# Leaving out thirty identity products from the last expert stage of an eight-core transformer kernel

## The chip, the cores and the metric

The kernel runs on all 8 cores of one Trainium2 chip. Every core does the same program on its own eighth of the batch (8 sequences of 64 positions, 128 features). The metric is the device time of the slowest core in microseconds (us); lower is better.

## The reference, cut to what matters

Four layers follow one another. Each adds a gated cross attention with a context and then a gated mixture of experts to `x`. The change touches the last step only, the experts of layer 3, for half of a core's rows:

```python
h_norm = layer_norm(h, rn_g, rn_b)
g = softmax(einsum('bsd,ed->bse', h_norm, router_w))
top2_w, top2_idx = top_k(g, 2)
top2_w = top2_w / (sum(top2_w) + EPS_GATE)
hid = einsum('bsd,edh->bseh', h, w1)              # 4 experts, 256 wide each
hid = relu(layer_norm(hid, ln_g, ln_b))
expert_out = einsum('bseh,ehd->bsed', hid, w2)
out = sum(top2 of expert_out * top2_w)
x = x + tanh(g_ffn[3]) * layer_norm(out, on_g, on_b)
```

## The kernel before, in words

A core has 512 rows, in 4 tiles of 128 rows. Two tiles make a group, so every phase (A0, F0, A1, F1, A2, F2, A3, F3: attention and experts of the layers) runs twice, for group 0 and group 1. The order of the pieces on each engine is written out by hand in one list per engine (for TensorE, `TENSOR_ORDER`), so that one group's attention lies beside the other group's experts. The last piece, F3.1 (phase F3, group 1), has nothing beside it: after attention A3.1 has ended there is no other work left on the chip.

F3.1 goes like this. VectorE and GpSimd normalise the rows (`expert_yt`, L623; GpSimd's `power`, L640, makes the factor). TensorE turns the two tiles (L665), ScalarE takes them out of PSUM (L678), TensorE multiplies by the router (L1949) and then does `up(0)` and `up(1)` (L1923): for each tile the hidden layer of all four experts, two products of 512 columns. ScalarE sums the squares of the hidden values (L1990), VectorE adds epsilon (L2034), GpSimd makes the factor (L640), VectorE scales the hidden layer into `z` (`normed`, L2040), first for tile 0, then for tile 1. Only when both are done can TensorE turn `z` back (L1967, eight chunks `q`), with ScalarE's relu behind each chunk (L2008); each pair of chunks is an expert, whose down products (L1978) VectorE mixes with its weight (L2051, L2053). A norm (L2083 to L2099), its factor on GpSimd, and the store to memory end the kernel.

`idle_matmuls(n)` multiplies the identity by itself `n` times into PSUM bank `CB`, which nobody reads afterwards. In F3.1 it stands at two places: 10 products ahead of the wait for the rows, and 20 behind `up(1)`, ahead of the wait for `z`. In the profile each float32 product is two records of TensorE, so thirty products are 60 records of L1929.

Of the kernel before, what the change touches and what calls it, by code (L numbers as in the profile page):

```python
# [16 lines left out]
P = 128  # L17
# [194 lines left out]
CA, CB, CC, CD = 4, 5, 6, 7  # L212
# [449 lines left out]
def turn_rows(nc, K, bank, source):  # L662

    for i in range(TG):
        last = nc.tensor.transpose(bank[:, i * P:(i + 1) * P], source[:, i, :], K.ident[:, :])  # L665
    return last
# [845 lines left out]
def turn(p, g):  # L1512

    return EXPERT.index(p) * GROUPS + g
# [401 lines left out]
def l3_experts_tensor(nc, pe, K, g):  # L1916
    p = F3
    V, L, yT = K.v[p], K.ln[p], K.yT_f[turn(p, g) % 2]
    mm, bank = nc.tensor.matmul, K.bank

    def up(i):
        for x in range(2):
            mm(bank[H3_BANKS[i][x]], yT[:, i * P:(i + 1) * P],  # L1923
               K.w1[:, 2 * x:2 * x + 2, :].rearrange("p e h -> p (e h)"), start=True, stop=True).then_inc(K.gu_psum.sem, 1)

    def idle_matmuls(n):

        for _ in range(n):
            mm(bank[CB][:, 0:P], K.ident[:, :], K.ident[:, :], start=True, stop=True)  # L1929

    if g == 0:
        yield
        pe.wait_ge(K.c_ready.sem, K.c_ready.ended(F2, 1))
        pe.wait_ge(K.w3_steps, W3_PREPARED)
        mm(bank[R_BANK][:, 0:E3], K.rn_b[:, :], K.rcol[F3], start=True, stop=True).then_inc(K.bias3_psum, 1)
    yield
    if g:
        idle_matmuls(10)
        pe.wait_ge(L.x_done.sem, L.x_done.ended(F3, 0))
    else:  # L1940
        pe.wait_ge(K.bias3_steps, 2)
    pe.wait_ge(L.y_ready.sem, L.y_ready.value(p, g, 1))
    turn_rows(nc, K, bank[R_BANK], L.yt).then_inc(L.yT_psum.sem, 1)
    yield
    pe.wait_ge(L.yT_ready.sem, L.yT_ready.value(p, g, 1))
    if g == 0:
        pe.wait_ge(K.prod_made.sem, K.prod_made.ended(F2, 1))
    for i in range(TG):
        last = mm(bank[R_BANK][:, i * E3:(i + 1) * E3], yT[:, i * P:(i + 1) * P], K.rcol[p], start=True, stop=True)  # L1949
    last.then_inc(K.logits_psum.sem, 1)  # L1950
    up(0)
    yield
    if g == 0:
        pe.wait_ge(L.x_done.sem, L.x_done.ended(F2, 1))
    pe.wait_ge(K.route_steps.sem, K.route_steps.value(p, g, 1))
    up(1)
    if g:
        idle_matmuls(20)
    for q in range(Q3 + 2):
        if q < Q3:  # L1960
            yield
            if q == 0:
                pe.wait_ge(K.z_ready.sem, K.z_ready.value(p, g, TG))
            if q >= 2:
                pe.wait_ge(K.hid_ready.sem, K.hid_ready.value(p, g, q - 1))
            for i in range(TG):
                last = nc.tensor.transpose(bank[T3_BANKS[q % 2]][:, i * P:(i + 1) * P], V.z[:, i, q * P:(q + 1) * P],  # L1967
                                           K.ident[:, :])
            last.then_inc(K.zT_psum.sem, 1)
        if q >= 3 and q % 2:  # L1970
            e = (q - 3) // 2
            yield
            pe.wait_ge(K.hid_ready.sem, K.hid_ready.value(p, g, 2 * e + 2))
            if e >= 2:
                pe.wait_ge(K.mix_steps.sem, K.mix_steps.value(p, g, e - 1))
            for i in range(TG):
                for c in range(2):
                    last = mm(bank[D3_BANKS[e % 2]][:, i * D:(i + 1) * D], V.hid[(2 * e + c) % 4][:, i * P:(i + 1) * P],  # L1978
                              K.w2[:, 2 * e + c, :], start=c == 0, stop=c == 1)
            last.then_inc(K.down_done.sem, 1)  # L1980
# [299 lines left out]
def tensor_program(nc, pe, K):  # L2280
    programs = {"keysA0": small_context_tensor(nc, pe, K, A0), "keysA1": small_context_tensor(nc, pe, K, A1),
                "keysA2": l2_context_tensor(nc, pe, K), "keysA3": l3_context_tensor(nc, pe, K)}
    for p, g, stage in STAGES:
        if p in (A0, A1):
            programs[stage] = small_tensor(nc, pe, K, p, g)
        elif p in (A2, A3):
            programs[stage] = (l2_tensor if p == A2 else l3_tensor)(nc, pe, K, g)
        elif p in CHUNKS:
            programs["front" + stage] = experts_front_tensor(nc, pe, K, p, g)
            programs["up" + stage] = experts_up_tensor(nc, pe, K, p, g)  # L2290
            programs["down" + stage] = experts_down_tensor(nc, pe, K, p, g)
        else:
            programs[stage] = l3_experts_tensor(nc, pe, K, g)
    in_turn(TENSOR_ORDER, programs)
# [75 lines left out]
```

## Time and profile before

| | before |
|---|---|
| median of 3 runs | 285.68 us (285.03, 285.68, 286.69) |
| the profiled execution's own time | 284.04 us |
| span of its slowest core, core 0 | 282.3 us |
| spans of the cores | 278.8 to 282.3 us (core 7: 282.2, core 2: 281.9) |
| mean granted TensorE clock | 0.964 to 0.978 |

The span runs from the first to the last instruction of a core; 1.7 us of the execution's own time lie around it. The granted clock is a share of 2.4 GHz: at 0.50 TensorE runs at its lower level, 1.2 GHz.

### The profile page before, as it was taken

Reading aid. Unit: us, or ns where it says so; the run is one execution under the profiler, and the core shown is the slowest. Engines: PE = TensorE matmul, PEld = TensorE weight load, DVE = VectorE, ACT = ScalarE, POOL = GpSimd, SP = SyncE. Lnnn points to the kernel's source line nnn. Section 1 sums busy time; section 2 is a strip of 40 time slices with the busy share of each in tenths; the row PEclk is TensorE's granted clock in tenths of the full one; section 3 lists DMA queues with packets and bytes.
Section 4 is the critical chain, followed back from the end, with each engine's and each line's share of the span. In section 5 each row is a group of like instructions: output and inputs, shape, how many; then the busy total and the mean of one; then the engine's idle time right before and its main releaser. Section 6 shows DMA issues by size and latency. Waiting matters only on the chain.

```text
span 282.3 us, 5049 instructions; the slowest of 8 cores (278.8 to 282.3 us)
## 1 busy us (share of the span) xinstructions
PE 242.6 (86%) x1802; PEld 184.8 (65%) x1802; DVE 201.0 (71%) x654; ACT 113.1 (40%) x265; POOL 109.1 (39%) x163
## 2 busy tenths in 40 slices
PE   0698878999998999799999999999489996887972
PEld 0345664788857888488887787788346763755761
DVE  7609659989987768767888897666556777695274
ACT  2265744543225413335234441544245527540450
POOL 3258035059238840074502663702226245013201
PEclk9999999999999999999999999999979999798898
DMA  5993000299538000691005000000000000000000
GB/s 133 248 363 132 3 0 0 70 227 293 222 99 201 4 0 1 180 330 44 0 1 151 3 0 0 0 2 2 0 2 2 0 1 2 1 0 21 0 0 19
DMA packets 6088, 19.47 MB, mean 69 GB/s; under 512 B 1600, under 2 KB 2544, under 8 KB 5680
## 3 DMA queue, kind: packets, MB, share of 16 engines
q1 hardware_dynamic: 6064, 19.16, 23.1%
q8 instruction: 14, 0.23, 0.3%
q14 instruction: 10, 0.08, 0.1%
HBM read 18.81 MB, written 0.34 MB: 68 GB/s over the span
## 4 chain that ended last, share of the span: by engine, by line
PE 52%; DVE 16%; issue 11%; DMA 8%; POOL 6%; ACT 4%; SPq 1%; POOLq 0%; DVEq 0%
PE ps L1615 11%; PE ps L1598 8%; PE ps L1599 7%; DMA work<-c_scratch 4%; DMA rows<-in_rows 2%; DVE expert_yt L623 2%; PE ps L1923 2%; PE ps L665 2%; PE ps L1978 2%; DVE work L1704 2%; POOL work L1687 2%; PE ps L823 1%; POOL attn L786 1%; PE ps L814 1%; DVE work L1697 1%
## 5 line engine op out<-in xcount | busy, mean ns | idle before, releaser
L1687 POOL TENSOR_TENSOR work<-work 128x256 f32<-128x256 f32 x64 | 46.3, 742 | 42.3 <-DMA work<-c_scratch 24.9
L1658 ACT ACTIVATE work<-ps 128x256 f32<-128x256 f32 x88 | 32.8, 383 | 46.3 <-PE ps L1599 46.2
L1697 DVE SCALAR_TENSOR_TENSOR work<-work,ps 128x256 f32<-128x256 f32 x88 | 36.4, 414 | 19.1 <-ACT work L1658 18.8
L1615 PE MATMUL ps<-work,raw 128*128 128x256 f32 x176 | 46.0, 385 | 2.1 <-POOL work L1687 2.1
L1598 PE MATMUL ps<-yT_expert,raw 128*128 128x256 f32 x144 | 44.9, 393 | 0.6 <-ACT vd L1237 0.5
L1599 PE MATMUL ps<-yT_expert,raw 128*128 128x256 f32 x144 | 43.3, 383 | 0.0
L1704 DVE SCALAR_TENSOR_TENSOR work<-work,ps 128x256 f32<-128x256 f32 x88 | 36.6, 416 | 1.7
L1615 PEld LDWEIGHTS ps<-work,raw 128*128 128x128 f32 x176 | 31.4, 190 | 7.3 <-POOL work L1687 2.7
L1599 PEld LDWEIGHTS ps<-yT_expert,raw 128*128 128x128 f32 x144 | 27.7, 192 | 3.8
L1598 PEld LDWEIGHTS ps<-yT_expert,raw 128*128 128x128 f32 x144 | 24.7, 191 | 6.3 <-DVE work L1704 2.4
L786 POOL TENSOR_TENSOR attn<-kT,diag 128x512 f32<-128x512 f32 x16 | 16.3, 1042 | 19.4 <-PE ps L806 14.5
L640 POOL TENSOR_TENSOR raw<-raw,minus_half 128x4 f32<-128x4 f32 (+2 forms) x7 | 7.2, 1021 | 33.5 <-DVE raw L2088 22.1
L640 POOL TENSOR_TENSOR expert_rstd<-expert_rstd,minus_half 128x2 f32<-128x2 f32 x10 | 7.0, 704 | 27.7 <-DVE expert_rstd L617 27.1
L1679 POOL TENSOR_TENSOR work<-yT_expert,work 128x256 f32<-128x256 f32 x16 | 11.9, 757 | 14.5 <-ACT work L1648 13.4
L929 DVE TENSOR_REDUCE attn<-ps 128x16 f32<-128x1024 f32 x8 | 9.8, 1219 | 9.1 <-PE ps L806 9.1
L640 POOL TENSOR_TENSOR attention_rstd<-attention_rstd,minus_half 128x2 f32<-128x2 f32 x8 | 5.8, 722 | 20.2 <-DVE attention_rstd L617 20.1
L881 ACT ACTIVATE attn<-attn 128x1024 f32<-128x1024 f32 x8 | 8.4, 1056 | 9.8 <-DVE attn L941 5.3
L2008 ACT ACTIVATE raw<-ps,cols 128x256 f32<-128x256 f32 x16 | 8.4, 560 | 9.5 <-PE ps L1967 9.2
L886 ACT ACTIVATE attn<-ps 128x1024 f32<-128x1024 f32 x8 | 8.2, 1025 | 9.6 <-PE ps L814 9.6
L814 PE MATMUL ps<-ident,attn 128*128 128x128 f32 x64 | 8.6, 277 | 2.1 <-ACT attn L881 2.1
L1967 PE MATMUL ps<-ident,raw 128*128 128x128 f32 x32 | 6.4, 313 | 4.4 <-DVE raw L2040 3.9
L1598 PE MATMUL ps<-work,raw 128*128 128x256 f32 x32 | 9.9, 391 | 0.2
(239 smaller groups left out, 452.7 us busy)
## 6 DMA issues: line engine op xcount, KB each, us to landing
work<-c_scratch SPq DMA_DIRECT2D x16, 256.0 KB, 6.2
raw<-in_experts SPq DMA_DIRECT2D x3, 1152.0 KB, 14.2
raw<-in_experts SPq DMA_DIRECT2D x4, 768.0 KB, 10.7
work<-c_scratch SPq DMA_DIRECT2D x4, 512.0 KB, 6.2
raw<-in_experts SPq DMA_DIRECT2D x2, 960.0 KB, 13.8
w_x<-in_w_x SPq DMA_DIRECT2D x1, 896.0 KB, 16.5
w_c<-in_w_c SPq DMA_DIRECT2D x1, 576.0 KB, 9.5
raw<-in_experts_up SPq DMA_DIRECT2D x1, 512.0 KB, 12.5
```

What stands on the lines that cost most here:

```text
L640: pool.tensor_tensor(out, source, K.minus_half[:, 0:source.shape[1]], ALU.pow).then_inc(ready, 1)
L786: last = pool.tensor_tensor(V.kbd[i][:, y, :, :], K.kT[p][:, t, y, :].unsqueeze(1).to_broadcast([P, HP, SEQ]), K.diag[:, :].unsqueeze(2).t ...
L814: last = nc.tensor.transpose(bank[PT_SMALL[i][j // 4]][:, (j % 4) * P:(j % 4 + 1) * P], pr[:, j * P:(j + 1) * P], K.ident[:, :])
L929: dve.tensor_reduce(mx, scores_of(i), axis=AX.X, op=ALU.max).then_inc(steps.sem, steps.one())
L1598: mm(bank[:, 0:GC], weight(K, p, j, 0), moving, start=True, stop=True)
L1599: mm(bank[:, GC:2 * GC], weight(K, p, j, 1), moving, start=True, stop=True).then_inc(K.gu_psum.sem, 1)
L1615: nc.tensor.matmul(d_bank[:, 0:GC], weight(K, p, j, 2), V.prod[chunk_number(p, g, j) % PRODS], start=j == 0, stop=j == J - 1).then_inc(K.d ...
L1658: act.activation(V.th[n % 3], K.bank[up_bank(p, g, j)][:, 0:GC], ACT.Tanh, scale=0.5).then_inc(K.th_ready.sem, 1)
L1679: pool.tensor_tensor(V.yc[r % YCS], yT[:, :], V.c[:, r, :], ALU.mult).then_inc(K.yc_made.sem, 1)
L1687: pool.tensor_tensor(prod, prod, V.c[:, r, :], ALU.mult).then_inc(K.hid_made.sem, 1)
L1697: dve.scalar_tensor_tensor(out=V.gate[n % 2], in0=V.th[n % 3], scalar=1.0, in1=bank[:, 0:GC], op0=ALU.add, op1=ALU.mult).then_inc(K.gate_m ...
L1704: dve.scalar_tensor_tensor(out=V.prod[n % PRODS], in0=V.gate[n % 2], scalar=0.5, in1=bank[:, GC:2 * GC], op0=ALU.mult, op1=ALU.mult).then_ ...
```

## The change

Both calls and the helper are left out. Nothing else is edited; the names and the waits stay.

```diff
-    def idle_matmuls(n):
-
-        for _ in range(n):
-            mm(bank[CB][:, 0:P], K.ident[:, :], K.ident[:, :], start=True, stop=True)
-
@@
     yield
     if g:
-        idle_matmuls(10)
         pe.wait_ge(L.x_done.sem, L.x_done.ended(F3, 0))
@@
     up(1)
-    if g:
-        idle_matmuls(20)
     for q in range(Q3 + 2):
```

On TensorE this is the end of the program; the lines of the edited function move up by 5 to 8 (L1929 is gone, L1949 is now L1943, L1967 is L1959, L1978 is L1970).

```order
 L1314 MATMUL ps<-ident,attn 128x128
 L1319 MATMUL ps<-w_x,attn 128x128
-L1929 MATMUL ps<-ident 128x128 x10
-L665 MATMUL ps<-ident,expert_yt 128x128 x2
-L1949 MATMUL ps<-router,yT_expert 128x4 x2
+L665 MATMUL ps<-ident,expert_yt 128x128 x2
+L1943 MATMUL ps<-router,yT_expert 128x4 x2
 L1923 MATMUL ps<-raw,yT_expert 128x512 x4
-L1929 MATMUL ps<-ident 128x128 x20
```

Behind the last product of the attention (L1319) now come the turns of the rows at once, and behind `up(1)` comes the first turn of `z`. No instruction changes its place among those that stay.

## Rows read from the trace of the kernel before

**Rows 1.** The page: the span, and the granted clock in 40 equal slices.

```profile
span 282.3 us, 5049 instructions; the slowest of 8 cores (278.8 to 282.3 us)
PEclk9999999999999999999999999999979999798898
```

**Rows 2.** The chain that ended last, from 248 us on: start, length, what.

```profile
257.00 0.61 DVE expert_yt L623 x2
...
259.24 3.45 PE ps L1923 x4
262.69 0.02 issue
262.71 1.58 ACT raw L1990 x8
...
267.42 1.01 POOL raw L640
```

**Rows 3.** Timeline of core 0 in F3.1: start, length, engine, operation, [idle before <-releaser].

```profile
254.14 0.49 PE L1319 MATMUL ps<-w_x,attn 128*128 128x128 f32 x2 [0.37 <-ACT attn L1384]
...
254.46 2.40 PE L1929 MATMUL ps<-ident 128*128 128x128 f32 x20
...
257.75 0.41 PE L665 MATMUL ps<-ident,expert_yt 128*128 128x128 f32 x2 [0.89 <-DVE expert_yt L623]
...
258.63 0.61 PE L1949 MATMUL ps<-router,yT_expert 128*128 128x4 f32 x4 [0.47 <-ACT yT_expert L678]
...
259.10 5.38 PE L1923 MATMUL ps<-raw,yT_expert 128*128 128x512 f32 x8
...
264.31 4.63 PE L1929 MATMUL ps<-ident 128*128 128x128 f32 x40
...
270.18 0.66 PE L1967 MATMUL ps<-ident,raw 128*128 128x128 f32 x4 [1.24 <-DVE raw L2040]
...
272.00 1.06 PE L1978 MATMUL ps<-raw 128*128 128x128 f32 x8
...
272.89 0.60 PE L1967 MATMUL ps<-ident,raw 128*128 128x128 f32 x4
...
273.33 1.06 PE L1978 MATMUL ps<-raw 128*128 128x128 f32 x8
...
274.66 2.21 PE L1978 MATMUL ps<-raw 128*128 128x128 f32 x16
```

**Rows 4.** Stretches of core 0: PE, PEld, DVE, ACT, POOL busy, then PEclk.

```profile
259.31:262.73 3.42, 3.42 (x5) 1.36 (x5) 0.68 (x4) 0.02 (x1) 0.11 (x1) 0.50 0.02 5
264.31:270.18 5.87, 4.63 (x42) 4.44 (x40) 3.62 (x11) 1.65 (x9) 2.02 (x2) 1.00 0.00 0
270.18:276.87 6.69, 6.23 (x48) 5.36 (x48) 3.91 (x22) 4.08 (x8) 0.00 (x0) 1.00 0.00 0
```

**Rows 5.** Core 3 at the start of F2.1: three stretches, then its timeline of PE.

```profile
197.33:199.37 2.04, 0.00 (x0) 0.00 (x0) 1.74 (x10) 0.00 (x0) 0.51 (x1) 1.00 0.00 0
199.37:202.78 3.41, 1.88 (x8) 1.52 (x9) 1.62 (x8) 0.38 (x1) 1.62 (x3) 0.50 0.00 0
202.78:206.20 3.42, 3.42 (x11) 2.41 (x10) 1.97 (x15) 1.05 (x3) 0.00 (x0) 0.50 0.01 2
...
200.34 0.69 PE L665 MATMUL ps<-ident,expert_yt 128*128 128x128 f32 x2 [3.01 <-DVE expert_yt L623]
201.59 0.99 PE L1546 MATMUL ps<-router,yT_expert 128*128 128x8 f32 x4 [0.56 <-ACT yT_expert L678]
202.43 0.67 PE L665 MATMUL ps<-ident,attention_yt 128*128 128x128 f32 x2
```

**Rows 6.** The same place on core 0, timeline of PE.

```profile
202.81 0.44 PE L665 MATMUL ps<-ident,expert_yt 128*128 128x128 f32 x2 [3.01 <-DVE expert_yt L623]
203.81 0.58 PE L1546 MATMUL ps<-router,yT_expert 128*128 128x8 f32 x4 [0.56 <-ACT yT_expert L678]
```

**Rows 7.** Core 0 in F3.0: a stretch, then its timeline of PE.

```profile
242.25:245.66 3.41, 3.41 (x16) 3.41 (x17) 1.89 (x12) 2.41 (x6) 0.00 (x0) 0.50 0.00 0
...
242.74 1.91 PE L1978 MATMUL ps<-raw 128*128 128x128 f32 x8
244.44 1.06 PE L1967 MATMUL ps<-ident,raw 128*128 128x128 f32 x4
245.29 1.23 PE L1978 MATMUL ps<-raw 128*128 128x128 f32 x8
```

**Rows 8.** VectorE's scaling and ScalarE's squares in both groups: ns min/median/max.

```profile
L2040 DVE TENSOR_SCALAR raw<-ps,raw x16: 474/477/485, 235.7 to 269.6; 128x256 f32<-128x256 f32 x16
...
L1990 ACT ACTIVATE raw<-ps x16: 376/384/396, 232.8 to 265.6; 128x256 f32<-128x256 f32 x16
```

## The prediction, made before the changed kernel ran

> **What bounds the kernel now.** I read the page first. Its row of the granted clock stands at nine tenths or more for most of the span and dips in the last quarter [rows 1], so TensorE's clock is worth following there. Then I took the chain that ended last over the last 30 us. It shows F3.1 as one string without a second piece of work beside it: normed rows, the turns, the `up(0)` products for 3.45 us, ScalarE's squares, GpSimd's power, VectorE's scaling, and then the same power and scaling for the second tile [rows 2]. Whatever is late in this string is late at the end.
>
> The timeline of core 0 shows where TensorE waits in it [rows 3]. Its last identity record of the first ten ends at 256.86, and the turns of the rows start at 257.75, released by VectorE. So the ten delay nobody: there are 0.89 us between. The forty records of the other twenty run from 264.31 to 268.94, and the turns of `z` start at 270.18, again released by VectorE, after 1.24 us of waiting. They delay nobody either. As work they cost nothing, and taken by themselves they can give nothing back.
>
> What they do is fill two gaps of TensorE: 254.63 to 257.75 and 264.31 to 270.18 [rows 3]. The reader is to look at the clock of the stretches. Over the second gap it is 1.00 with the products in it, and it stays 1.00 to the last product at 276.87 [rows 4]. Over `up(0)` and `up(1)` it is 0.50 from 259.31 to 262.73, although the ten were there [rows 4]. The first ten thus do not keep the clock up for `up`, in this execution. The trace has the answer to what a bare gap does as well. At the start of F2.1 TensorE sat 3.01 us without work. On core 3 the clock fell to 0.50 at 199.37, after 2.04 us of the gap, and came back only at 206.20 [rows 5].
>
> **Part one: the ten products.** Without them the gap from the last attention product to the turns is some 3.1 us, as long as the 3.01 us before F2.1 [rows 3, 5]. I take it that the clock is already low at 257.75. The fall that came at 259.31 just comes sooner; the work that follows lengthens by this much:
> - The turns to the router: on core 3 at the low clock 200.34 to 201.59 is 1.25 us; on core 0 at full clock, same code, 202.81 to 203.81 is 1.00 us [rows 5, 6]. Plus 0.25 us.
> - The router's four records to the next product: low 201.59 to 202.43 is 0.84 us [rows 5], in F3.1 at full clock 258.63 to 259.10 is 0.47 us [rows 3]. Plus 0.37 us.
> - `up(0)` already runs almost wholly at the low clock, so it only starts 0.62 us later and costs nothing more as long as the clock comes back where it did.
> Sum of part one: 0.6 us. It lies on the path, since ScalarE's squares wait for `up(0)` [rows 2]. Bounds: 0 if the clock is still full until 259, 1.0 if a late return also slows `up(1)` enough to hold the second tile's squares.
>
> **Part two: the twenty products.** The gap is now 264.3 to 270.2, 5.87 us of nothing on TensorE [rows 4]. That is nearly twice the gap in which core 3 fell to 0.50. I take it as given that the turns of `z` begin at the low clock, at about 270.8. What is open is how long it lasts. Two rows bound it. In F3.0 a low stretch lasted 3.41 us, and TensorE was busy through all of it [rows 7]. On core 3 it lasted 6.83 us: 0.97 us before the work came back and 5.86 us behind; TensorE was busy for 1.88 us of the first 3.41 us and all through the rest [rows 5]. The start of the `z` part is like the latter. Four turns, a wait for ScalarE, two turns, a wait, and only then dense work from 272.00, 1.82 us after the first turn [rows 3]. The gap here is longer than core 3's, so the fall may lie further ahead of the first turn. I take 5.5 us of low clock from the first turn on.
>
> The price, in two pieces:
> - The first piece, from the first turn to the first down product, is partly waiting. Four turns with nothing between take 0.85 us low (244.44 to 245.29) [rows 7] and 0.44 us full (272.89 to 273.33) [rows 3]. Plus 0.4 us; this piece is then 2.2 us long.
> - The rest is bound by TensorE: it is busy for 6.23 of 6.69 us [rows 4]. An expert's eight down records and four turns take 2.55 us low (242.74 to 245.29) [rows 7] against 1.33 us full (272.00 to 273.33) [rows 3]. In the remaining 5.5 - 2.2 = 3.3 us of low clock it does what takes 3.3 x 1.33 / 2.55 = 1.7 us at full clock. Plus 1.6 us.
> Sum of part two: 2.0 us. Nothing hides it. VectorE's mixing waits for each expert's products, and the norm and the store wait for the last.
>
> **What could come back.** If the identity products had slowed their neighbours, there would be a gain. VectorE's scaling takes 474 to 485 ns in all 16 of its calls, eight of them in group 0 without such products, and ScalarE's squares 376 to 396 ns in all 16 [rows 8]. So I put this at nothing.
>
> **Sum.** 0.6 + 0.4 + 1.6 = 2.6 us, on each of the slow cores, which have the same stage. Against the profiled execution, 284.04 + 2.6 = 286.6 us. That execution is 1.6 us faster than the median of the three runs, so on the median it is 285.68 + 2.6 = 288.3 us, 0.9% slower.
>
> **A rule weighed.** The `z` part is half turns; if TensorE's turns did not help to bring the clock back, the low clock would last longer. In F3.0 the stretch 242.25 to 245.66 holds four turns between two sets of down products, and the clock came back at its end [rows 7]. The Trainium skill says, in "TensorE: Matmul & The Clock Gate", section "Part 4: PE-mode transpose", that a transpose does not count as activity for the clock the way other products do. By the row the sum is 2.6 us. By the page's rule it would be the long case below, 4.2 us. The same page, in the section "Why this matters for your kernels", warns against long idle gaps between bursts, which drop the clock to its lower level; by that rule both gaps cost, and the trace agrees [rows 5].
>
> **The rivals.**
> - *A short low stretch.* The clock is back 3.41 us after it fell, as in F3.0 [rows 7], say 2.1 us after the first turn. Then only the scattered start is slowed: 0.6 + 0.4 = 1.0 us, 286.7 us. For it: the low stretches over `up` and in F3.0 are this long [rows 4, 7]. Against it: they were filled with dense work, and core 3's, with a thin start, was not [rows 5]. 0.16.
> - *A long one.* The low clock comes back one more such stretch later, as it would if turns did not help, 8.9 us from the first turn. Past the first 2.2 us, 6.7 us low do 3.5 us of work: plus 3.2. Sum 0.6 + 0.4 + 3.2 = 4.2 us, 289.9 us. Against it: TensorE is without a pause from the first down product on. 0.08.
> - *No change.* The clock holds through the gaps or falls outside the waited-for part, and the products were idle in fact: 285.7 us. Against it stands the fall in a gap of 3.01 us [rows 5]. 0.09.
> - *Faster.* The fall of the clock moves from 259.31 to before the turns, and its return moves with it, so that `up(0)` runs at full clock. The low stretch over `up` is 3.42 us long [rows 4]; at full clock the same records need half, so this gives back 1.7 us, less 0.25 for the turns: -1.45 us, 284.2 us, if the `z` part costs nothing. It decides as soon as the `z` part costs less than 1.45 us. For it: the low stretch does shift. Against it: the clock came back in this trace only behind dense work, and ahead of `up(0)` there is none. 0.05.
>
> **How the numbers follow.** The forecast has 0.62, with its own range of 287.1 to 289.2 us (low clock for 3.4 to 7 us from the first turn, which is 0.6 to 2.3 us for the second piece, and part one 0.4 to 0.8 us). A change of 0.5%, 1.4 us, is about what a measurement of this kernel can tell from none. Slower by more than that: the forecast, the long case and a little of the short one, 0.72. Within it: the short case mostly and no change, 0.23. Faster: 0.05. The range from 286.5 to 289.6 us takes in the short case and most of the long one; it leaves out no change, faster and the far end of the long case, under 0.2.
>
> **What would show it.** In the changed kernel's trace the granted clock is 0.50 when the first L665 of F3.1 starts; `up(0)` starts about 0.6 us later after those turns than before; the clock falls a second time between `up(1)` and the turns of `z`, and is 0.50 through the first expert's down products, whose eight records take about 1.7 us from start to start instead of 0.89. From the first turn of `z` to the last product it takes 8.7 us, not 6.7. VectorE, ScalarE and GpSimd keep their times per instruction. I am wrong if the clock stays at 1.00 through the gap, or if it is back before the first down product.

## The result and the profile after

The changed kernel takes 288.55 us (median of 15 runs) against 285.68 us (15 runs of the kernel before on the same chip). The ratio is 1.0091, with a 95% interval from 1.0066 to 1.0116, so it is slower by 0.9%; one run of 306.93 us was disturbed and is left out of the ratio. The forecast was 288.3 us.

The profiled execution of the changed kernel took 287.33 us; its slowest core is core 3, with a span of 285.6 us. The page shows the clock lower at the very end than before [rows 1]:

```profile
span 285.6 us, 4929 instructions; the slowest of 8 cores (281.3 to 285.6 us)
PEclk9999999999999999999999999999879999795768
```

The timeline of core 0 is the one to lay beside [rows 3]. Columns: start, length, engine, line, operation, [idle before <-releaser]. L1943 is the router, L1923 `up`, L1959 the turns of `z`, L1970 the down products.

```profile
255.44 0.66 PE L665 MATMUL ps<-ident,expert_yt 128*128 128x128 f32 x2 [3.12 <-DVE expert_yt L623]
256.57 1.01 PE L1943 MATMUL ps<-router,yT_expert 128*128 128x4 f32 x4 [0.47 <-ACT yT_expert L678]
257.44 5.13 PE L1923 MATMUL ps<-raw,yT_expert 128*128 128x512 f32 x8
268.36 1.12 PE L1959 MATMUL ps<-ident,raw 128*128 128x128 f32 x4 [5.78 <-DVE raw L2032]
269.70 1.14 PE L1959 MATMUL ps<-ident,raw 128*128 128x128 f32 x4 [0.23 <-ACT raw L2000]
270.64 1.92 PE L1970 MATMUL ps<-raw 128*128 128x128 f32 x8
272.35 1.06 PE L1959 MATMUL ps<-ident,raw 128*128 128x128 f32 x4
273.20 1.46 PE L1970 MATMUL ps<-raw 128*128 128x128 f32 x8
274.49 0.60 PE L1959 MATMUL ps<-ident,raw 128*128 128x128 f32 x4
274.93 2.21 PE L1970 MATMUL ps<-raw 128*128 128x128 f32 x16
```

The waits of 3.12 and 5.78 us are the two gaps, now open, and VectorE ends them, as before. The first down products start 1.71 us ahead of the next turns (270.64 to 272.35), against 0.89 us in [rows 3]. The last sixteen take their old 2.21 us. The stretches of core 0 give the reason (PE, PEld, DVE, ACT, POOL busy, then PEclk), to be read beside [rows 4]:

```profile
255.44:260.37 4.93, 4.45 (x10) 2.51 (x11) 1.52 (x6) 0.38 (x1) 1.37 (x2) 0.50 0.00 0
260.37:262.60 2.23, 2.20 (x5) 0.66 (x4) 0.11 (x1) 1.68 (x9) 0.00 (x0) 1.00 0.00 0
262.60:268.36 5.76, 0.00 (x1) 0.01 (x1) 3.52 (x11) 1.57 (x8) 2.02 (x2) 0.90 0.00 0
268.36:274.03 5.67, 5.44 (x24) 4.88 (x25) 2.68 (x18) 3.05 (x6) 0.00 (x0) 0.50 0.02 3
274.03:277.15 3.12, 3.11 (x26) 2.73 (x24) 1.22 (x4) 1.03 (x3) 0.00 (x0) 1.00 0.00 0
```

The clock is at its lower level when the rows are turned, comes back within `up`, falls again in the second gap, and stays low for 5.67 us from the first turn of `z`. The slowest core, core 3, shows a variant: low through nearly all of `up`, then again.

```profile
258.29:266.45 8.16, 7.68 (x14) 3.64 (x14) 1.68 (x7) 2.06 (x10) 1.86 (x3) 0.50 0.00 0
266.45:271.68 5.23, 0.58 (x3) 0.01 (x1) 3.55 (x10) 1.57 (x8) 1.51 (x2) 0.83 0.00 0
271.68:276.69 5.01, 4.78 (x21) 4.21 (x22) 2.68 (x18) 2.40 (x5) 0.00 (x0) 0.50 0.01 3
```

VectorE and ScalarE keep their times, as against [rows 8]:

```profile
L2032 DVE TENSOR_SCALAR raw<-ps,raw x16: 475/476/485, 236.4 to 271.1; 128x256 f32<-128x256 f32 x16
...
L1982 ACT ACTIVATE raw<-ps x16: 376/385/398, 233.5 to 268.2; 128x256 f32<-128x256 f32 x16
```

### The profile page after: what moved, and what is told of

Same layout as the page of the kernel before. It is cut to its first block, busy times and chain, and to the rows that moved or that the text cites. A ratio compares the mean times of both kernels' runs of the same rounds, so it can differ in the third digit from the quotient of the medians.

```text
span 285.6 us, 4929 instructions; the slowest of 8 cores (281.3 to 285.6 us)
## 1 busy us (share of the span) xinstructions
PE 240.9 (84%) x1742; PEld 181.9 (64%) x1742; DVE 201.0 (70%) x654; ACT 113.0 (40%) x265; POOL 108.7 (38%) x163
## 4 chain that ended last, share of the span: by engine, by line
PE 55%; DVE 15%; issue 11%; DMA 8%; POOL 4%; ACT 4%; SPq 1%; POOLq 0%; DVEq 0%
PE ps L1615 11%; PE ps L1598 9%; PE ps L1599 8%; DMA work<-c_scratch 4%; PE ps L1923 3%; DMA rows<-in_rows 3%; PE ps L665 2%; DVE expert_yt L623 2%; PE ps L1970 2%; DVE work L1704 2%; PE ps L823 1%; POOL attn L786 1%; PE ps L814 1%; DVE work L1697 1%; PE ps L1077 1%
## 5 line engine op out<-in xcount | busy, mean ns | idle before, releaser
L1697 DVE SCALAR_TENSOR_TENSOR work<-work,ps 128x256 f32<-128x256 f32 x88 | 36.4, 414 | 20.0 <-ACT work L1658 19.8
L1615 PE MATMUL ps<-work,raw 128*128 128x256 f32 x176 | 46.4, 388 | 2.0 <-POOL work L1687 2.0
L1679 POOL TENSOR_TENSOR work<-yT_expert,work 128x256 f32<-128x256 f32 x16 | 11.8, 754 | 15.4 <-ACT work L1648 13.4
L1959 PE MATMUL ps<-ident,raw 128*128 128x128 f32 x32 | 7.5, 373 | 7.6 <-DVE raw L2032 7.3
L1959 PEld LDWEIGHTS ps<-ident,raw 128*128 128x128 f32 x32 | 4.9, 189 | 10.0 <-DVE raw L2032 8.7
L665 PE MATMUL ps<-ident,expert_yt 128*128 128x128 f32 x16 | 3.7, 314 | 8.3 <-DVE expert_yt L623 8.3
## 6 DMA issues: line engine op xcount, KB each, us to landing
raw<-in_experts SPq DMA_DIRECT2D x3, 1152.0 KB, 13.9
raw<-in_experts SPq DMA_DIRECT2D x4, 768.0 KB, 10.8
```

The source lines that it names most:

```text
L1615: nc.tensor.matmul(d_bank[:, 0:GC], weight(K, p, j, 2), V.prod[chunk_number(p, g, j) % PRODS], start=j == 0, stop=j == J - 1).then_inc(K.d ...
L1679: pool.tensor_tensor(V.yc[r % YCS], yT[:, :], V.c[:, r, :], ALU.mult).then_inc(K.yc_made.sem, 1)
L1697: dve.scalar_tensor_tensor(out=V.gate[n % 2], in0=V.th[n % 3], scalar=1.0, in1=bank[:, 0:GC], op0=ALU.add, op1=ALU.mult).then_inc(K.gate_m ...
```

## The experiments

Spans of cores differ by several us from one execution to the next for reasons that lie long before F3.1. So beside the ratio I read one length on each of the eight cores: **the stage**, from the first turn of the rows in F3.1 (L665) to the end of the last down product, worked out from the timeline of each core. What follows it, the norm and the store, takes 5.4 to 5.5 us everywhere.

| kernel | ratio to before (95%) | stage on the 8 cores, us | `z` part (first turn of `z` to the last down product), us |
|---|---|---|---|
| before | 1 | 18.9 to 19.2 | 6.7 |
| changed | 1.0091 (1.0066 to 1.0116) | 21.7 to 21.9 | 8.8 to 8.9; 8.5 on three |
| only the ten out | 1.0080 (1.0044 to 1.0115) | 21.2 to 21.4 on six; 19.8, 20.0 | 8.3 on six; 6.7 |
| only the twenty out | 1.0089 (1.0054 to 1.0124) | 21.4 to 21.5 | 8.9 to 9.2 |
| thin products | 1.0093 (1.0051 to 1.0134) | 21.7 to 21.9; 22.3 on two | 8.8; 8.0, 8.1 on the two |
| turns instead | 1.0019 (0.9982 to 1.0055) | 18.9 to 19.2; 17.5 on one | 6.7 |
| more around `up` | 0.9976 (0.9945 to 1.0008) | 17.5 on six; 19.0 on two | 6.7; 8.2 on two |
| more around `up`, 24 behind | 0.9936 (0.9910 to 0.9962) | 17.5 | 6.7 |
| ten out, 24 behind | 1.0040 (1.0009 to 1.0071) | 19.6 on six; 20.5, 20.6 | 6.7; 6.6 on the two |
| three gaps filled | 0.9898 (0.9864 to 0.9932) | 17.5 | 6.7 |

**Only the ten out.** This undoes half of the change, the twenty behind `up(1)`.

```diff
     if g:
-        idle_matmuls(10)
         pe.wait_ge(L.x_done.sem, L.x_done.ended(F3, 0))
```

> Only the ten products ahead of the turns of the rows are left out; the twenty stay. Theory (the gaps lower TensorE's clock, each on its own account): part one alone, +0.6 us, ratio 1.002; the granted clock is 0.50 when the first L665 of F3.1 starts, up(0) starts 1.99 us after it instead of 1.35, and it is 1.00 from the first turn of z to the last product, 6.7 us. Rival (the ten do nothing, as the clock is low through up anyway): 0.0 us and the first L665 at full clock. Rival (the ten are the whole matter, since a late return of the clock shifts the rest): +2.9 us, ratio 1.010.

Measured: 1.0080, four times what I expected. The turns start at the low clock and `up(0)` starts 2.01 us after them, as expected. But on six of eight cores the clock fell once more within the `z` part, with all twenty products at their place. Core 0, timeline and then stretches:

```profile
263.11 4.63 PE L1929 MATMUL ps<-ident 128*128 128x128 f32 x40
269.05 0.66 PE L1966 MATMUL ps<-ident,raw 128*128 128x128 f32 x4 [1.31 <-DVE raw L2039]
...
270.88 1.54 PE L1977 MATMUL ps<-raw 128*128 128x128 f32 x8
```

```profile
267.80:271.27 3.47, 1.76 (x12) 1.29 (x13) 3.15 (x19) 1.66 (x4) 0.00 (x0) 1.00 0.00 0
...
271.27:274.68 3.41, 3.41 (x18) 3.41 (x18) 0.78 (x3) 1.40 (x3) 0.00 (x0) 0.50 0.00 0
```

Ahead of the fall at 271.27 TensorE was busy for 1.76 of 3.47 us: the 1.31 us that the twenty leave open, and the scattered turns. In the kernel before the same thin stretch is there, but no fall came in it. On cores 2 and 4 of this run it did not come either, and their stage is 20.0 and 19.8 us, 0.6 to 0.9 more than before, near the price of 0.6 us that I had put on the ten. So the ten are worth 0.6 to 0.9 us directly, and 1.6 us more where the clock then falls in the `z` part. On core 2 `up` was slow to its end and only 0.18 us stayed open ahead of `z`. On core 4 1.32 us were open, as on the six; why the clock held there is open.

**Only the twenty out.**

```diff
     up(1)
-    if g:
-        idle_matmuls(20)
     for q in range(Q3 + 2):
```

> Only the twenty products behind up(1) are left out; the ten stay. Theory: part two alone, +2.0 to +2.2 us, ratio 1.0075; the stretch from L665 to the first turn of z as before, 12.4 us, the stretch from that turn to the last product 8.8 us instead of 6.7, the clock 0.50 in its first 5 to 5.7 us. Rival (the twenty do nothing by themselves): 0.0 us. The two parts of e1 and e2 together should give the 2.9 us of the whole change; if they overlap, the sum is larger.

Measured: 1.0089, and on every core a stage of 21.4 to 21.5 us, 2.3 us more than before. `up` is as before; core 1 from the first turn of `z`:

```profile
271.14:277.30 6.16, 5.93 (x27) 5.37 (x28) 2.68 (x18) 3.06 (x6) 0.00 (x0) 0.50 0.00 0
```

The low clock lasts for 6.16 us here instead of 5.67, and the `z` part 9.0 us instead of 8.8. The mechanism holds, and its size is near what was expected. Together with the first run it shows that the two parts overlap: 2.1 and 2.3 us apart, 2.7 us together. The ratios cannot show more than that, as their intervals overlap.

**Thin products.** All thirty stay, but with a moving operand of 4 columns, so this kernel keeps the instructions and leaves out nearly all of their streaming.

```diff
-            mm(bank[CB][:, 0:P], K.ident[:, :], K.ident[:, :], start=True, stop=True)
+            mm(bank[CB][:, 0:4], K.ident[:, :], K.ident[:, 0:4], start=True, stop=True)
```

> All thirty products stay at their places, but each has 4 columns instead of 128, so that TensorE has the same number of instructions and hardly streams. Theory (it is TensorE's activity that holds the clock): as the changed kernel, +2.9 us, ratio 1.010, with the clock at 0.50 from the first turn of z for 5 us or more. Rival (what counts is that instructions keep coming to TensorE, whatever their size, or that its queue is not empty): as before, 0.0 us, clock 1.00 through the z part.

Measured: 1.0093, not distinguishable from the changed kernel's 1.0091. On core 1, the slowest, the forty thin records fill the gap for as long as the full ones did, and the clock is low all the same:

```profile
266.80 4.52 PE L1929 MATMUL ps<-ident 128*128 128x4 f32 x40
272.75 1.11 PE L1967 MATMUL ps<-ident,raw 128*128 128x128 f32 x4 [1.43 <-DVE raw L2040]
```

```profile
272.75:278.40 5.65, 5.42 (x24) 4.85 (x25) 2.68 (x18) 3.03 (x6) 0.00 (x0) 0.50 0.00 0
```

This settles the main question. The instructions and their busy time in the profile are the same, and with 4 columns in place of 128 the clock is not held: it is what TensorE streams that counts here, and the rival falls. Widths between the two were not tried.

On cores 2 and 5 this kernel is not quite the changed one. The clock is low nearly to the end of `up(1)` there, and the forty thin records take 5.8 us and run into the turns of `z`, with no wait left. Core 2:

```profile
260.46 6.75 PE L1923 MATMUL ps<-raw,yT_expert 128*128 128x512 f32 x8
267.04 5.78 PE L1929 MATMUL ps<-ident 128*128 128x4 f32 x40
272.68 1.09 PE L1967 MATMUL ps<-ident,raw 128*128 128x128 f32 x4
```

The first turn of `z` comes 14.2 us after L665 on these two cores, against 13.4 us on the three cores of the changed kernel with the same slow `up`. So part of their 22.3 us is real work delayed by filler.

**Turns instead.**

```diff
-            mm(bank[CB][:, 0:P], K.ident[:, :], K.ident[:, :], start=True, stop=True)
+            nc.tensor.transpose(bank[CB][:, 0:P], K.ident[:, :], K.ident[:, :])
+            nc.tensor.transpose(bank[CB][:, 0:P], K.ident[:, :], K.ident[:, :])
```

> Each product of the identity is replaced by two turns (transposes) of the identity, which are one record each, so that the gap is filled for as long as before, with turns alone. Theory (turns count as activity like products, as F3.0's stretch suggested): as before, 0.0 us, clock 1.00 through the z part. Rival (the Trainium skill, TensorE: Matmul & The Clock Gate, Part 4: PE-mode transpose: turns do not count the same way): as the changed kernel, +2.9 us, clock 0.50 at the start of the z part.

Measured: 1.0019, no difference that can be told. The `z` part is 6.7 us on all eight cores; on core 4, the slowest, the clock is 1.00 through the filled gap and through `z`:

```profile
264.90:271.10 6.20, 6.20 (x45) 4.95 (x43) 2.24 (x7) 3.24 (x17) 2.01 (x2) 1.00 0.00 0
271.10:279.00 7.90, 6.06 (x48) 5.37 (x48) 5.29 (x26) 4.08 (x8) 0.00 (x0) 1.00 0.00 0
```

Float32 turns keep the clock up here as products do. The Trainium skill says in "TensorE: Matmul & The Clock Gate", section "Part 4: PE-mode transpose", that a transpose does not count as activity the way other products do; these float32 turns do not bear it out, and the measurement decides. On core 1 the clock did not fall around `up` at all, and its stage is 17.5 us. So a fall there is not bound to come, and more filler might prevent it on every core.

**More around `up`.** That core suggests the opposite of the change.

```diff
-        idle_matmuls(10)
+        idle_matmuls(13)
...
     turn_rows(nc, K, bank[R_BANK], L.yt).then_inc(L.yT_psum.sem, 1)
+    if g:
+        idle_matmuls(2)
```

> The kernel before with more products around up: 13 instead of 10 ahead of the turns of the rows, and 2 more between those turns and the router's products. Theory (up ran at the low clock only because its gap was not filled enough): the clock is 1.00 through up, L665 to the first turn of z takes 10.9 us instead of 12.4, and the time falls by 1.5 us, ratio 0.995. Open within the theory: z now starts earlier against the clock's own rhythm, so the clock may fall in the z part, as it did on six cores with only the ten out; that would give the 1.6 us back. Rival (up lowers the clock by itself, by its load): nothing changes in up, 0.0 us.

Measured: 0.9976, not distinguishable from no change. On all eight cores `up` now runs at full clock, and L665 to the first turn of `z` takes 10.8 us instead of 12.4. On cores 5 and 7 the clock then falls in the `z` part, the case that was left open, and gives 1.5 us back. Core 7, first `up` and then the `z` part:

```profile
257.23:266.69 9.46, 9.43 (x58) 7.17 (x58) 3.79 (x13) 3.63 (x18) 3.37 (x4) 1.00 0.01 2
268.05:276.22 8.17, 7.72 (x48) 6.85 (x48) 3.90 (x22) 4.18 (x8) 0.00 (x0) 0.79 0.00 0
```

Averaged over all eight cores and the runs that the ratio uses, a core's span is 280.4 us against 281.5 us before, so the cores did gain. As the metric is the slowest of eight, two cores may hide part of such a gain; this trace does not show it, as its slowest core is core 3 (283.3 us), whose stage is 17.5 us.

**More around `up`, and 24 behind.** As before it, with `idle_matmuls(24)` in place of `idle_matmuls(20)`.

> As the run before it, and 24 instead of 20 products behind up(1), so that 0.3 us of TensorE's gap ahead of z are left instead of 1.2. Theory: the clock is 1.00 from the first turn of the rows to the last product on every core; L665 to the last product 17.5 us instead of 19.2; -1.6 us, ratio 0.994. Rival (more products only add load or delay z): 0.0 us or slower.

Measured: 0.9936 (283.99 us median), faster, and the stage is 17.5 us on all eight cores. The slowest, core 7:

```profile
256.14 3.07 PE L1929 MATMUL ps<-ident 128*128 128x128 f32 x26
259.43 0.41 PE L665 MATMUL ps<-ident,expert_yt 128*128 128x128 f32 x2 [0.22 <-DVE expert_yt L623]
...
260.78 3.68 PE L1923 MATMUL ps<-raw,yT_expert 128*128 128x512 f32 x8
264.30 5.52 PE L1929 MATMUL ps<-ident 128*128 128x128 f32 x48
270.25 0.66 PE L1969 MATMUL ps<-ident,raw 128*128 128x128 f32 x4 [0.43 <-DVE raw L2042]
```

```profile
256.00:277.00 21.00, 19.81 (x142) 16.48 (x141) 11.04 (x48) 7.71 (x26) 4.14 (x5) 1.00 0.02 7
```

`up` takes 3.68 us instead of 5.38 [rows 3], and no product delays real work: VectorE still ends both waits.

**Ten out, 24 behind.** As the run with only the ten out, with `idle_matmuls(24)` in place of `idle_matmuls(20)`.

> The ten products are left out as in the run with only the ten out, and 24 instead of 20 stand behind up(1). Theory (with only the ten out, z came later against the clock's rhythm, and the 1.2 us left open ahead of z together with the thin start of the z part let the clock fall once more): with the gap closed the z part is back at 6.7 us on every core, and only part one is left, +0.6 us on the stage, ratio 1.002. Rival (the low clock in the z part comes from the low stretch before it): z part 8.3 us as with the ten out, +2.1 us, ratio 1.007.

Measured: 1.0040, with 1.002 expected, which lies within the interval. The `z` part is back at 6.6 to 6.7 us on all eight cores, so closing most of the open 1.3 us was enough to keep the clock up in it, and the low stretch before it was not the reason. The thin start of the `z` part stayed as it was; what it adds was not tried by itself. On six cores the stage is 19.6 us, 0.4 to 0.7 over before. On cores 1 and 3 it is 20.6 and 20.5 us, which was not expected. There the clock stayed low nearly to the end of `up(1)`, and the 24 products then run right into the turns, with no wait left between them. Core 1:

```profile
257.28 6.72 PE L1923 MATMUL ps<-raw,yT_expert 128*128 128x512 f32 x8
263.83 5.52 PE L1929 MATMUL ps<-ident 128*128 128x128 f32 x48
269.19 0.60 PE L1966 MATMUL ps<-ident,raw 128*128 128x128 f32 x4
```

The first turn of `z` comes 13.9 us after L665 on these two, against the 13.4 us of the changed kernel's cores with the same slow `up`: here the filler itself costs 0.5 us.

**Three gaps filled.** As "more around `up`, 24 behind", and in addition 12 products ahead of the turns of the rows in F2.1 with 2 behind them, and 11 ahead of the turns of `z` in F3.0:

```diff
+    if (p, g) == (F2, 1):
+        for _ in range(12):
+            mm(K.bank[CC][:, 0:P], K.ident[:, :], K.ident[:, :], start=True, stop=True)
...
+            if q == 0 and g == 0:
+                for _ in range(11):
+                    mm(bank[CD][:, 0:P], K.ident[:, :], K.ident[:, :], start=True, stop=True)
```

> As the run with up and z filled, with two further gaps of TensorE closed: 12 products ahead of the turns of the rows at the start of F2.1 and 2 behind them, and 11 products ahead of the first turn of z in F3.0. Theory: the low stretches at 200 to 208 us and at 242 us go as well, each worth up to 1.7 us where TensorE bounds the work, so -3 to -5 us against before, ratio 0.982 to 0.99. Rival (those stretches lie beside other work and are hidden): no better than the run with up and z filled.

Measured: 0.9898 (282.86 us median), 1.0% under the kernel before, at the edge of what was expected. Its interval overlaps that of the kernel with 24 behind (0.9936); that it is faster than that one shows in the mean span of all cores over the runs that the ratios use, 278.3 us against 279.8 us. The two old low stretches are gone, but on each core one of 3.4 us now begins between 208 and 215 us and one between 249 and 256 us. On core 0 they begin at 210.95 us, within the experts of F2.1, and at 251.91 us, where the attention A3.1 ends and the filler ahead of F3.1 begins. Core 0, PE busy and PEclk:

```profile
196.00:212.00 16.00, 13.45 (x85) 0.97 0.01 2
238.00:256.00 18.00, 16.60 (x133) 0.91 0.03 9
```

So part of the low clock was moved and not removed. How much either of the two fillings is worth by itself was not tried.

## Why the prediction was right, and where a step fell short

**The identity products as work: right.** The waits around them were ended by VectorE before and are ended by VectorE after, with 3.12 and 5.78 us of open gap. The first wait begins where the attention ends and is the same 3.12 us long that the gap was with the ten in it. They cost nothing and gave nothing back.

**The price of the turns and the router: right.** L665 to the router takes 1.13 us instead of 0.88 (+0.25, as said), the router to `up` 0.87 instead of 0.47 (+0.40, said +0.37). `up(0)` starts 2.00 us after the first turn instead of 1.35.

**`up` itself: right on five cores, short on three.** On cores 0, 1, 2, 5 and 7 L665 to the first turn of `z` takes 12.9 to 13.1 us, 0.5 to 0.7 over before. On cores 3, 4 and 6 the clock came back so late that `up(1)` was slowed as well, and it is 13.4 us, 0.8 to 1.0 over, near the upper bound of part one. The step that was mis-sized is "costs nothing more as long as the clock comes back where it did": on three cores it did not come back there. The total does not show it. On the same three cores the `z` part is 0.3 us shorter, and the stage is 21.8 to 21.9 us, as on the others; that these two misses cancel is luck. These cores have the three longest spans, but because their F3.1 starts later (L665 at 256.7 to 258.3 us, against 254.1 to 255.9).

**The `z` part: right.** Low from the first turn for 5.7 to 5.8 us on five cores and 5.0 us on cores 3, 4 and 6 (I took 5.5); 8.8 to 8.9 and 8.5 us to the last product (I said 8.7). The low clock outlasted the thin start, as on core 3 at the start of F2.1 [rows 5]. That the thin start is the reason is argued from that row; no run changed it alone.

**The sum.** Said 2.6 us. The stage grew by 2.6 to 2.8 us, the medians by 2.9, and the ratio of 1.0091 on 285.68 us is 2.6 us.

**The two parts as separate prices: wrong.** I read "The first ten thus do not keep the clock up for `up`" and priced them at 0.6 us, whatever the twenty do. Taken out alone they cost 2.0 to 2.3 us on six cores, since the clock then falls once within the `z` part, and the twenty alone cost 2.3 us (2.0 were said). In the whole change the error does not show, because the `z` part is at the low clock anyway and can only be slowed once. It would have shown in a prediction of half the change.

**The rivals.** That nothing changes and that something comes back are ruled out by the ratio. The short and the long low stretch are ruled out by the lengths above, 5.0 to 5.8 us on every core. That turns do not count is ruled out by the run with turns instead, and that presence of instructions is enough by the thin products.

## What to carry to other kernels

Where one engine's string of small steps sets the end, look at the granted clock of the stretch and not only at TensorE's waits: filler products that release nobody may hold the clock for the real ones behind them. Here they did it with 128 columns and not with 4. Filler that left the last 1.0 to 1.3 us ahead of `z` open kept the clock up on all cores in the kernel before and only on some in two others; with 0.4 us open it held on all. But filler that runs up to the next real product can delay it, as on two cores with 24 behind a slow `up`. Try more filler before less, and take the two sides of a stage together: taking the ten out ahead of `up` brought a fall of the clock in the `z` part.

## What the runs showed of the hardware that was not expected

- Thin products of 4 columns take as long in the profile as full ones (4.52 against 4.63 us for forty records) and do not hold the clock, so the busy share of PE is a poor guide to it. Behind an `up` at the low clock they took 5.8 us and delayed real work.
- Float32 turns held the clock as float32 products did: `z` part 6.7 us with either.
- The same program in one execution has its clock fall at a place on some cores and not on others: six of eight with only the ten out, two of eight with more around `up`. The 1.5 to 1.6 us that such a fall costs here is about half of the 3.4 us that it lasts.
